# Two-choice experts in an order set by load alone, with smaller capacities, a later first weight load and an earlier clearing of their rows

**Profiler page.** One profiled execution on the slowest core, in us unless ns is written; L12 is line 12 of the kernel. 1 busy time (PEld: TensorE's weight loads), 2 busy tenths in 40 slices (PEclk: granted clock), 3 DMA queues, 4 the chain that ended last, 5 costly groups with the idle time before them and its releaser, 6 DMA issues. The chain is left out here.

```text
span 3978.0 us, 42414 instructions
## 1 busy us (share of the span) xinstructions
PE 3366.0 (85%) x12635; PEld 1911.1 (48%) x12636; DVE 2258.8 (57%) x3331; ACT 1520.0 (38%) x4385; POOL 2042.2 (51%) x1879
## 2 busy tenths in 40 slices
PE   6888977999919989547498799999999972999994
PEld 6885433444405445334475344444444442445552
DVE  8862246999967777610323688888888842011111
ACT  0121105999920000211221577777777751000000
POOL 2867776777637777767777444444444402000002
PEclk9999988999959999769799899999999995999997
DMA  2002027888857877356311433333333306232422
GB/s 86 3 3 45 3 44 196 244 238 240 205 112 227 223 213 213 73 163 213 67 10 10 133 91 91 92 95 95 90 91 93 95 15 214 109 115 80 156 77 85
DMA packets 242728, 462.46 MB, mean 116 GB/s; under 512 B 104793, under 2 KB 115121, under 8 KB 242312
## 3 DMA queue, kind: packets, MB, share of 16 engines
q0 software_dynamic: 120000, 305.04, 29.6%
q1 hardware_dynamic: 120263, 151.20, 12.0%
q10 hardware_dynamic: 2304, 4.20, 0.3%
HBM read 410.92 MB, written 48.61 MB: 116 GB/s over the span
## 5 line engine op out<-in xcount | busy, mean ns | idle before, releaser
L2745 PE MATMUL edges_sum_p<-edges_msg,edges_hot 128*125 128x512 f32 x1408 | 618.9, 592 | 1.6 <-DVE all_XT L2613 1.6
L2553 POOL DMA_INDIRECT edges_rows_g<-T,edges_idx x352 | 436.8, 1241 | 151.9 <-issue 82.3
L170 POOL DMA_INDIRECT rec<-sent_recs,sent_place x330 | 404.1, 1225 | 193.1 <-issue 100.9
L170 POOL DMA_INDIRECT rec<-sent_recs,all_place x320 | 389.7, 1218 | 147.5 <-issue 104.8
L1441 POOL DMA_INDIRECT gat_xl<-XL,gat_recs x360 | 352.5, 979 | 186.5 <-issue 107.0
L1798 PE MATMUL sums_sum_p<-gat_xl,sums_hot 128*125 128x512 f32 x720 | 403.1, 653 | 41.8 <-issue 39.5
L2745 PEld LDWEIGHTS edges_sum_p<-edges_msg,edges_hot 128*125 128x125 f32 x1408 | 256.9, 187 | 301.2 <-issue 301.2
L2090 PE MATMUL moe_up_p<-moe_xt,moe_W 128*128 128x512 f32 (+10 forms) x1280 | 395.3, 471 | 6.7 <-DMA moe_W<-in_L_ffn_W 4.1
L2732 PE MATMUL edges_w_p<-filters_wf,edges_ht 128*128 128x512 f32 x704 | 320.3, 598 | 6.5 <-ACT edges_w_p L2681 6.5
L2090 PEld LDWEIGHTS moe_up_p<-moe_xt,moe_W 128*128 128x128 f32 x1280 | 240.0, 193 | 164.7 <-issue 90.0
L2669 ACT ACTIVATE edges_msg<-edges_msg,edges_recs 128x128 f32<-128x128 f32 x1056 | 317.7, 387 | 3.4 <-DVE edges_msg L2602 3.4
(11 more groups left out here) (478 smaller groups left out, 6347.2 us busy)
## 6 DMA issues: line engine op xcount, KB each, us to landing
moe_W<-in_L_ffn_W SPq DMA_DIRECT2D x16, 1024.0 KB, 8.6
moe_W<-in_L_ffn_w_gate SPq DMA_DIRECT2D x8, 2048.0 KB
moe_W<-in_L_ffn_w_up SPq DMA_DIRECT2D x8, 2048.0 KB
moe_W<-in_L_ffn_w_down SPq DMA_DIRECT2D x8, 2048.0 KB
scores_rows_r<-scores_rows SPq DMA_DIRECT2D x15, 750.0 KB
moe_rows<-moe_zeros SPq DMA_DIRECT2D x1, 6400.0 KB, 18.4
gat_xl<-XL,gat_recs POOLq DMA_INDIRECT x360, 3.8
edges_rows_g<-T,edges_idx POOLq DMA_INDIRECT x352, 3.6
```

Source lines behind the costliest of these rows:

```text
L170: self.nc.gpsimd.indirect_dma_start(out=self.dram[:, :], out_offset=IndirectOffsetOnAxis(ap=self.place[:, j:j + 1], axis=0), in_=self.recs ...
L2553: nc.gpsimd.indirect_dma_start(out=rows_g[:, b, q, :], out_offset=None, in_=table[:, :], in_offset=IndirectOffsetOnAxis(ap=idx[:, b, q:q + ...
L2745: last = nc.tensor.matmul(sum_p[0:TR, part * 512:(part + 1) * 512], hot[:, b, q], msg[:, b, q, F1 + part * 512:F1 + (part + 1) * 512], sta ...
```

**Old kernel.**

| | value |
|---|---|
| time, median of 3 (lowest to highest) | 3976.33 us (3975.22 to 3978.83) |
| the profiled execution's own time, and its span | 3979.78 us, 3978.0 us |
| TensorE busy | 3366.0 us (85%) |
| VectorE busy | 2258.8 us (57%) |
| GpSimd busy | 2042.2 us (51%) |
| ScalarE busy | 1520.0 us (38%) |
| granted TensorE clock, mean | 0.923 |
| edge stage, first record load | 2197.9 us |
| last mixture, first instruction to the first transposed tile | 3311.4 to 3376.9 us |
| its matmuls | 3381.4 to about 3926 us |
| gather, sum and store | 3926 to 3978 us |

**Reference program.**

```python
def _moe(x, router_w, w_gate, w_up, w_down):          # E = 8 experts, K = 2 choices, D = 512, hidden 1024
    flat = x.reshape(-1, d)
    logits = flat @ router_w.T
    topk_vals, topk_idx = jax.lax.top_k(logits, K)
    topk_w = jax.nn.softmax(topk_vals, axis=-1)
    dense_w = jnp.zeros((s, E), dtype=flat.dtype).at[jnp.arange(s)[:, None], topk_idx].add(topk_w)
    g = jnp.einsum('sd,edh->esh', flat, w_gate)
    u = jnp.einsum('sd,edh->esh', flat, w_up)
    y = jnp.einsum('esh,ehd->esd', jax.nn.silu(g) * u, w_down)
    out = jnp.einsum('esd,se->sd', y, dense_w)
# second layer:
x = x + graph_convolution(layernorm(x)) + linear_attention(layernorm(x))
x = x + _moe(layernorm(x))
```

**Change tried.** The two-choice capacities change from 512, 512, 448, 384, 360, 336, 324, 324 (sum 3200, 27 tiles of rows) to 512, 400, 366, 336, 324, 312, 303, 264 (sum 2817, 26 tiles); those of the first layer's mixture stay. For the last mixture expert 0 is no longer put first by hand: all eight are ordered by load. SyncE therefore waits until the order is made, reads the first expert's number and then loads its weights, three loads of 2048 KB. The row area in DRAM is no longer cleared at the mixture's start (6400 KB) but at the start of the edge stage, behind the loads of the edge records, from a smaller tile of zeros (23 x 128 rows, in pieces of 1 KB).

```diff
--- before.py
+++ after.py
@@ -1811,11 +1811,26 @@
 
 
 
-CAPS = {1: [256, 256, 256, 224, 192, 192, 160, 128], 2: [512, 512, 448, 384, 360, 336, 324, 324]}
+CAPS = {1: [256, 256, 256, 224, 192, 192, 160, 128], 2: [512, 400, 366, 336, 324, 312, 303, 264]}
 FIXED_FIRST = 1e6
 
 
-def mixture(nc, m, name, layer, gated, w1s, w2, route, sides, finish, b1=None, b2=None, coming=None):
+class ClearedRows:
+
+
+    def __init__(self, nc, name, K):
+        self.slots = sum(CAPS[K])
+        self.lines = -(-self.slots // P)
+        self.dram = nc.dram_tensor(f"{name}_rows", [self.lines * P + K * N, D], F32).ap()
+        self.zeroed = nc.alloc_semaphore(f"{name}_rows_zeroed")
+
+    def clear(self, sp, zeros):
+
+        sp.dma_start(self.dram[0:self.lines * P, :].rearrange("(p s) (k d) -> p (s k) d", p=P, k=2),
+                     mid(zeros, 1, 2 * self.lines)).then_inc(self.zeroed, 16)
+
+
+def mixture(nc, m, name, layer, gated, w1s, w2, route, sides, finish, b1=None, b2=None, coming=None, cleared=None):
 
 
     n_exp = w2.shape[0]
@@ -1827,13 +1842,13 @@
         wts = s.sb("wts", [TR, K, NT])
         fetch = s.sb("fetch", [TR, K * NT], U32)
         over = m.over[0:1, layer:layer + 1]
-        sparse_experts(nc, m, name, gated, w1s, w2, route, n_exp, K, caps, left, over, wts, fetch, y_dram, sides, b1, b2, coming)
+        sparse_experts(nc, m, name, gated, w1s, w2, route, n_exp, K, caps, left, over, wts, fetch, y_dram, sides, b1, b2, coming, cleared)
         with nc.If(nc.values_load(over, min_val=0, max_val=1) > 0):
             dense_experts(nc, m, f"{name}_dense", gated, w1s, w2, n_exp, left, b1, b2)
         finish(wts, fetch, y_dram)
 
 
-def sparse_experts(nc, m, name, gated, w1s, w2, route, n_exp, K, caps, left, over, wts, fetch, y_dram, sides, b1, b2, coming):
+def sparse_experts(nc, m, name, gated, w1s, w2, route, n_exp, K, caps, left, over, wts, fetch, y_dram, sides, b1, b2, coming, cleared):
     F = w1s[0].shape[2]
     FC = F // P
     n1 = len(w1s)
@@ -1846,7 +1861,8 @@
     CT = max(tiles)
     J = K * NT
     slots = sum(caps)
-    rows_dram = nc.dram_tensor(f"{name}_rows", [slots + K * N, D], F32).ap()
+    rows_dram = cleared.dram if cleared is not None else nc.dram_tensor(f"{name}_rows", [slots + K * N, D], F32).ap()
+    fixed_first = not gated
     with Stage(nc, name) as s:
         W_all = s.sb("W", [P, 2, n1 * KC * F + FC * D])
         W1 = [[W_all[:, b, k * KC * F:(k + 1) * KC * F].rearrange("p (c f) -> p c f", c=KC) for k in range(n1)]
@@ -1900,6 +1916,9 @@
             s.sem(n) for n in ("turned", "xt_kept", "up_done", "gate_made", "hid_made", "y_kept", "y_stored", "act_past"))
         y_done = [s.sem(f"y_done{b}") for b in range(2)]
         scattered = s.pool_dma_sem(f"{name}_scattered")
+        turns_made = s.sem("turns_made")
+        if cleared is not None:
+            zeroed = cleared.zeroed
         per_load = 16 * (n1 + 1)
         b2_loaded = [s.sem(f"b2_loaded{b}") for b in range(2)]
 
@@ -1918,11 +1937,15 @@
             def _(sp):
                 if b1 is not None:
                     sp.dma_start(b1_rows[:], b1.rearrange("e (c p) -> (e c) p", p=P)).then_inc(r_loaded, 16)
-                sp.wait_ge(zeros_made, 1)
-
-                sp.dma_start(rows_dram[0:slots, :].rearrange("(p s) d -> p s d", p=P),
-                             mid(zeros[:], 1, slots // P)).then_inc(zeroed, 16)
-                load_weights(sp, 0, 0)
+                if cleared is None:
+                    sp.wait_ge(zeros_made, 1)
+                    sp.dma_start(rows_dram[0:slots, :].rearrange("(p s) d -> p s d", p=P),
+                                 mid(zeros[:], 1, slots // P)).then_inc(zeroed, 16)
+                if fixed_first:
+                    load_weights(sp, 0, 0)
+                else:
+                    sp.wait_ge(turns_made, 1)
+                    load_weights(sp, nc.sync.value_load(turn_i[0:1, 0:1], min_val=0, max_val=n_exp - 1), 0)
                 load_bias(sp, 0, 0)
                 if b1 is not None:
                     sp.wait_ge(r_loaded, 16)
@@ -1954,8 +1977,8 @@
                     o.mark(nc.vector.memset(caps_r[:, r:r + 1], float(caps[r])))
                     o.mark(nc.vector.memset(slot_r[:, r:r + 1], float(slot0[r])))
                 o.link(nc.vector.tensor_scalar(tie_r[:], m.iota_row[0:TR, 0:n_exp], -1.0, float(n_exp), ALU.mult, ALU.add))
-                o.mark(nc.vector.memset(tie_r[:, 0:1], FIXED_FIRST))
-                o.settle()
+                if fixed_first:
+                    o.link(nc.vector.memset(tie_r[:, 0:1], FIXED_FIRST))
                 route.choose(nc, dve, o, m.logits[:].rearrange("p (t e) -> p t e", t=NT), hits, wts, tmp, small, shifted, expd)
                 o.settle()
                 dve.sem_inc(hits_made, 1)
@@ -1985,7 +2008,7 @@
                 o.mark(nc.vector.tensor_reduce(turn_f[:], exp_at[:], AX.X, ALU.add))
                 o.link(nc.vector.tensor_tensor(at_rank[:], at_rank[:], mid(slot_r[:], 1, n_exp), ALU.mult))
                 o.link(nc.vector.tensor_reduce(slot_e[:], at_rank[:], AX.X, ALU.add))
-                o.mark(nc.vector.tensor_copy(turn_i[:], turn_f[:]))
+                nc.vector.tensor_copy(turn_i[:], turn_f[:]).then_inc(turns_made, 1)
                 o.link(nc.vector.tensor_tensor(rank[:], by_choice, mid(cap_e[:], 1, J), ALU.mult))
                 o.link(nc.vector.tensor_reduce(cap_j[:], rank[:], AX.X, ALU.add))
                 o.link(nc.vector.tensor_tensor(rank[:], by_choice, mid(slot_e[:], 1, J), ALU.mult))
@@ -2492,14 +2515,14 @@
 MW = 9 * F1
 
 
-def convolution(nc, m, fw, W1_s, W1_v, W2_s, W2_v, table, rec_dram, router):
+def convolution(nc, m, fw, W1_s, W1_v, W2_s, W2_v, table, rec_dram, router, coming_rows):
 
     with Stage(nc, "conv"):
-        conv_edges(nc, m, fw, table, rec_dram)
+        conv_edges(nc, m, fw, table, rec_dram, coming_rows)
         conv_nodes(nc, m, fw.agg, W1_s, W1_v, W2_s, W2_v, router)
 
 
-def conv_edges(nc, m, fw, table, rec_dram):
+def conv_edges(nc, m, fw, table, rec_dram, coming_rows):
     with Stage(nc, "edges") as s:
         recs = s.sb("recs", [P, G1, Q * REC1])
         wf1, wf2, bf1_c, bf2_r, half, zeros, agg = fw.wf1, fw.wf2, fw.bf1_c, fw.bf2_r, fw.half, fw.zeros, fw.agg
@@ -2538,6 +2561,7 @@
                 by_group = rec_dram.rearrange("(g p q) w -> p g (q w)", p=P, q=Q)
                 sp.dma_start(recs[:, 0:FIRST], by_group[:, 0:FIRST]).then_inc(loaded0, 16)
                 sp.dma_start(recs[:, FIRST:G1], by_group[:, FIRST:G1]).then_inc(loaded, 16)
+                coming_rows.clear(sp, zeros[:].bitcast(F32))
                 sp.wait_ge(loaded0, 16)
                 sp.wait_ge(loaded, 16)
 
@@ -2949,6 +2973,7 @@
     alpha = nc.dram_tensor("alpha", [G0 * GROUP, H], F32).ap()
     weight = nc.dram_tensor("weight", [G0 * GROUP, H], F32).ap()
 
+    rows1 = ClearedRows(nc, "moe1", 2)
     Stage.used.clear()
     with Stage(nc, "all") as s:
         m = Memory(s)
@@ -3014,10 +3039,10 @@
                     attention(nc, m, "mix1", *w1, share1(162, ER), omegas=(i["L1_mix_omega_q"], i["L1_mix_omega_k"]), held=held,
                               filters=filters)
             convolution(nc, m, filters, i["L1_gnn_W1_s"], i["L1_gnn_W1_v"], i["L1_gnn_W2_s"], i["L1_gnn_W2_v"], T1, rec1,
-                        i["L1_ffn_router_w"])
+                        i["L1_ffn_router_w"], rows1)
         clear_semaphores(nc)
         mixture(nc, m, "moe1", 1, True, [i["L1_ffn_w_gate"], i["L1_ffn_w_up"]], i["L1_ffn_w_down"],
-                Top2(i["L1_ffn_router_w"]), (none, none), lambda *y: collect_and_store(nc, m, "out", *y, out))
+                Top2(i["L1_ffn_router_w"]), (none, none), lambda *y: collect_and_store(nc, m, "out", *y, out), cleared=rows1)
 
 
 def kernel(**inputs):
```

**Effect.** Faster: a run takes 1.0% less time than it did.

| | before | changed |
|---|---|---|
| median | 3977.58 us (4 runs, 3975.22 to 3981.82) | 3938.14 us (4 runs, 3932.19 to 3941.93) |
| ratio to before, 95% interval | | 0.9895 (0.9883 to 0.9908) |
| the profiled execution's span | 3978.0 us | 3939.1 us |
| TensorE busy | 3366.0 us | 3324.0 us |
| GpSimd busy | 2042.2 us | 2040.5 us |

The change makes the kernel 39 us faster, inside the stated range of 3918 to 3942 us and 8 us above the point forecast of 3930 us.

A forecast was written before the change was run, and what follows sets the result against it. TensorE was taken as the limit in the last mixture once its matmuls run. The terms -41 - 7 - 2 + 2 + 2 = -46 us gave 3930 us, with a range of 3918 to 3942 us.

The forecast's parts named there:

- The terms against the gain: Mixture start and edge stage: 2 us for the late first weight load, 2 us for first gathers held up.
- the forecast's 2 and 2: 2 us of delay from the late first weight load, 2 us from 6 MB more at the edge stage's start.
- The gain: Last mixture: a shorter TensorE stream, -41 us for columns, -7 for a tile of rows, -2 for narrower transposes.
- the columns: Last mixture's matmuls: 383 capacity columns fewer, in 128 records each at 0.00084 us, give back 41 us.
- the tile: Last mixture: one tile of rows less is 16 down records of 0.432 us, 7 us.
- narrower transposes: Last mixture: about 2 us more gain, estimated from the transposes' share of the rows.
- The first weight load: Mixture start: begins about 19 us later, moves with the rows in 37 us as the scatters land; 2 us of delay.
- The clearing: Holds nothing at the mixture's start; in the edge stage 6 MB more may delay the first gathers, 2 us.
- The way to the slower side: Last mixture: an expert overflows its smaller capacity, the dense pass runs, near 5600 us; chance of slower 0.04.

The follow-up runs named there:

- the two tightest sets of capacities: The changed kernel with capacities cut to sum 2527: 3901.74 us; the same with 416 and 256 at the two ends, sum 2547: 3890.41 us.

**Why the prediction was right.**

The kernel is 39 us faster because TensorE has less to do in the last mixture: 383 capacity columns and one tile of rows fewer. The stream of its matmuls has almost no gap in either kernel, and between the end of the first expert's up matmuls and the last expert's first down matmul it is 49.0 us shorter (468.35 us before, 419.31 us after). With the old capacities put back and all else of the change kept, the kernel took 3983.74 us, 1.001 of before: the whole gain was gone. With the capacities cut further, by 290 columns and two tiles, the stream from the first up matmul to the last down matmul lost another 46.1 us. The terms against the gain came out right as a sum: with the old capacities the rest of the change cost 4 us, as the forecast's 2 and 2. Each of them by itself differs between traces by about its own size, so that part is not more than a good estimate.

**The gain.** The prediction took 41 us for the columns, 7 us for the tile and 2 us for narrower transposes. The first rests on a cost of 0.00084 us per column and matmul record, which the widths from 264 to 400 keep in the changed kernel. The sum of 50 us measured 49.0 us: 40.9 us in the gate and up matmuls, 6.8 us in the down matmuls, and 1.3 us for the transposes and all else between them. Two groups of one line with different widths were enough to give the price of a column.

**The first weight load.** It was moved from the mixture's start to behind the cast of the experts' order to integers, and the prediction gave it 2 us, by a sum of bytes against 310 GB/s: 37 us from its start. The stretch that holds it, from the cast to the first load of an expert's rows, grew by 1.3 us, from 40.70 to 41.98 us, and with the weights loaded early again it was 40.7 us. The sum held as a mean only: the traffic ran at 379 GB/s while the weights moved and at 230 and 109 GB/s in the last 16 us, when only scattered rows were left, and it was these that ended the stretch. Most of the load hides behind the 20 scatters, of which the last is issued 32 us after the cast whatever the weights do. In the other four traces with the late load the stretch took between 41.0 and 44.5 us, so 0.3 to 3.8 us is the honest size, and one trace can't say that 1.3 is nearer than 2.

**The clearing.** The prediction said that the clearing of the row area held nothing at the mixture's start and might cost 2 us at the start of the edges. The second came true: the edge and node stages grew by 2.1 us, and over all traces the third group of sums in the edge stage began 55.3 to 58.5 us after the first record load where the clearing lay there (five traces) and 54.1 and 54.6 us where it didn't. Their whole length alone wouldn't show it, since without the clearing it took 1111.6 us in one trace and 1113.2 in the other, and with it 1113.3 to 1115.0 us. The first is borne out with the weights loaded early: the stretch from the cast to the first row load took 40.7 us with the clearing at the mixture's start and without it. With the weights loaded late and the clearing put back it took 44.5 us, 2.6 us more than in the changed kernel, though the clearing had landed 3 us before the first weight load went out; the cause of these 2.6 us is open. From the edge stage's first record load to the end the two kernels took 1737.6 and 1738.0 us: moving the clearing brought no gain that these traces show.

**What the sum left out.** The measured median lies 8 us above the forecast. About 1 us of it is the kernel before, which came out at 3977.58 us and not at the 3976.33 us that the forecast started from. In the profiled pair 1 us is the stream, 2.5 us are the first expert's gate and up matmuls, which ran their first 5 us at the lower clock (0.50) and took 57.5 us where the same group took 55.0 us before, 1.3 us are the end from the last expert's down matmuls on, and 3.2 us come from stages that the change doesn't touch; the late load was 0.7 us cheaper than taken. The start of the edge stage moved by 10 us between traces of kernels with the same code ahead of it. The forecast took these for zero, and it was the range of 24 us, and no term of the sum, that had room for them.

**The way to the slower side.** The prediction named an expert that overflows its smaller capacity, with the dense pass over all experts and 5600 us. It didn't happen with the order by load. With expert 0 put first by hand again and the smaller capacities kept, it did, and the kernel took 5647.34 us in a single run, with 1648 us of dense matmuls. The risk was real in its mechanism and its price, and the new order is what took it away.

**What to carry to other kernels.**

Where an engine runs without gaps, the price of a unit of its work, taken from two rows of the same line with different shapes, gives the gain of a cut to a microsecond or two. The transfers that this change moved about cost 0 to 4 us each, and the same stretch differed by 2 to 3 us between traces of nearly the same code, so such a term needs several traces before it is believed. Capacities that are padded by position can be cut further once they are sorted by load, but the sorting has to come first. Choose the size of a tile also for the transfers that nothing hides: a last store from tiles of 122 rows took 9 us longer than one of 128. In the middle it did no harm: the changed kernel has tiles of 122 and 101 rows there, and from 3440 to 3864 us TensorE waited 2.3 us in all, for copies by ScalarE.

**What the runs showed of the hardware.**

- A store of 488 KB from tiles of 122 partitions took 13.8 us to the first gather behind it, at 38 GB/s and a DMA share of 0.11; one of 512 KB from 128 partitions took 4.5 us at 133 GB/s, one of 528 KB from 88 partitions 6.2 us and one of 648 KB from 108 partitions 5.95 us.
- TensorE's clock rose from 1.2 to 2.4 GHz about 4 us after the first transpose behind 54 us without work in the kernel before, and about 9 us after it in the changed kernel, with the same instructions; the later rise cost 2.5 us. In the other traces it came 3 to 4 us after the first transpose three times, at no cost to the first up group, and 7.3 and 9.0 us after it with the two tightest sets of capacities.
- A clearing of 5888 KB in pieces of 1 KB at the edge stage's start took 44.3 us to land, beside record loads and gathers; one of the same size at the mixture's start took 16.5 us. The third group of sums began 55.3 to 58.5 us after the stage's first load in the five traces that had the clearing there, and 54.1 and 54.6 us in the two without it.
- With 244 to 512 moving columns a float32 matmul record in a full stream cost 0.84 to 0.85 ns a column; a weight load of 0.19 us ran beside each and didn't show even at 244 columns (26.5 us for 128 records, 0.207 us each).
- While 6.3 MB of weights and the scattered rows moved together, the traffic ran at 379 GB/s, and the scatters took a median of 9.4 us from issue to landing; with the weights loaded early they took 5.6 us.
